# An embedding-lookup tower on one core: lookups for two groups at once, with one half kept in a side buffer

## The chip, the core and the metric

One core of a Trainium2 chip runs the whole program. The metric is the time of one execution in microseconds (us); lower is better. The engines work in parallel, each through its own list of instructions in order: TensorE (PE; PEld is its weight load), VectorE (DVE), ScalarE (ACT), GpSimd (POOL) and SyncE (SP), which here only issues transfers. Semaphores order them.

## What is computed

```python
# 2048 samples, 27 tables of 128 numbers per row; 1000, 1250, 12500 or 125000 rows
e = jnp.stack([tbl_0[ids[:, 0]], ..., tbl_26[ids[:, 26]]], axis=1)       # (2048, 27, 128)
z = jnp.einsum('bfd,bgd->bfg', e, e)[:, _TRIL_I, _TRIL_J]                # 351 pairs per sample
h = jnp.concatenate([z, dense_ctx], axis=1)                              # 367
h = jnp.maximum(h @ W_top1 + b_top1, 0.0)                                # 512
h = jnp.maximum(h @ W_top2 + b_top2, 0.0)                                # 256
y = h @ W_top3                                                           # (2048, 1)
```

## The kernel before

**Groups.** The samples are worked in 8 groups of 256 (`COLS`), each two tiles of 128. For a group, `et` holds the embeddings, transposed: 128 partitions (the embedding's index), 256 samples, 27 tables side by side (so one table's column is written with a step of 27).

**Hot tables** are the small ones, 11 at most, 10 in groups 0 and 3 (`N_HOT`). They lie in SBUF whole, split into a rounded part and a rest (`table_hi`, `table_lo`), in chunks of 128 rows: 8 chunks for each of tables k = 0 to 4, 10 for each of k = 5 to 10. Their rows are looked up by matmul: VectorE makes a one-hot matrix per chunk (`make_one_hots`, L765, 128x256, in a ring of 20), TensorE multiplies it with the chunk of both parts (`look_up`, L515 and L516). Two tables make a fill: one PSUM bank of 512 columns. ScalarE moves it into `et` (`move_hot`, L651). The ids come by broadcast transfers that SP issues into a ring of 6 (`load_hot_ids`), and VectorE makes them relative to a partition's first row (`localise_ids`, L750).

**Cold tables**, the rest (16 or 17), are gathered row by row by GpSimd (L476, one indirect transfer of 128 rows per table and tile) into `rows`, which holds one group; the gather for the next group into a place waits until TensorE has transposed that place (L498). Four transposes make a fill, moved by ScalarE (L639).

**The rest.** `row_pairs` (L531) multiplies each sample's 27 embeddings with each other, in 4 banks per group; ScalarE and VectorE move these in strips (L413), and SP's small transfers complete the layout (`complete_zt`, L368 and L372). Then layer 1 (L544), layer 2 (L562) and layer 3 (L579), with ReLUs on ScalarE (L657, L666).

**The order** is one list, `STEPS`, that all engines follow. In iteration g of it TensorE does the last two banks of pairs of group g-1 between the first lookups of group g, then the transposes of tile 0 among further lookups, then layer 1 of group g-1, pairs banks 0 and 1 of group g with the transposes of tile 1 and layer 2. ScalarE may move the first two lookups of a group (three in group 1) only once all pairs of the former group are done (`is_early`), since `et` has one copy. Fills go round 4 PSUM banks (`FILL_RING`); group 1's first two use the layers' banks. The last group's end is worked by tiles (L554, L571, L587).

Of the kernel before, what the change touches and what calls it, by code (L numbers as in the profile page):

```python
# [18 lines left out]
F32 = mybir.dt.float32  # L19
# [6 lines left out]
P = 128  # L26
BATCH = 2048
FEATURES = 27
DIM = 128
# [6 lines left out]

N_HOT = [10, 11, 11, 10, 11, 11, 11, 11]
MOST_HOT, LEAST_HOT = max(N_HOT), min(N_HOT)
# [38 lines left out]
def order():  # L77


    steps = []  # L80
    for g in range(GROUPS):
        hot = [("hot", g, j) for j in range(len(hot_fills(g)))]
        cold = [[("cold", g, t, j) for j in range(len(cold_fills(g)))] for t in range(GROUP_TILES)]
        b = g - 1
        if g == 0:
            steps += hot[:3] + cold[0] + hot[3:] + [("pairs", g, 0)]
            first_cold = cold[1]
            continue
        if b == 0:
            steps += [hot[0]] + first_cold[:2] + [("pairs", b, 1)] + first_cold[2:]  # L90
            steps += [hot[1], ("pairs", b, 2), hot[2], ("pairs", b, 3)]
        else:
            steps += [hot[0], ("layer3", b - 1), ("pairs", b, 2), hot[1], ("pairs", b, 3), hot[2]]
        steps += cold[0][:2] + [hot[3]] + cold[0][2:4] + hot[4:] + cold[0][4:]
# [75 lines left out]


def one_hot_parts():

    found, chunk = {}, 0
    for step in HOT_FILL:
        k0, n = hot_fills(step[1])[step[2]]
        for k in range(k0, k0 + n):
            for half, (c0, c1) in enumerate(halves(k)):
                found[step, k, half] = len(found), chunk
                chunk += c1 - c0  # L180
    return found


PARTS = one_hot_parts()
PART_ENDS = [first + halves(k)[half][1] - halves(k)[half][0] for (_, k, half), (_, first) in PARTS.items()]


def runs_of(step):

    k0, n = hot_fills(step[1])[step[2]]  # L190
    widths = CHUNKS_OF[k0:k0 + n]
    return [(w, widths.index(w), widths.index(w) + widths.count(w)) for w in sorted(set(widths))]
# [88 lines left out]
def build(nc, ids, ids_hot, tables, dense, w1, w2, vectors_dram, out):  # L281
    with ExitStack() as ctx:
# [105 lines left out]
        def h2_last_psum(t, m):  # L388
            return (mlp_ps, fill_ps)[t][m][:, 0:P]

        def raw_table(k):
            return raw[k % RAW_SLOTS][:, 0:CHUNKS_OF[k] * DIM].rearrange("p (c d) -> p c d", d=DIM)

        def load_hot_ids(engine, step):

            _, g, j = step
            k0, n = hot_fills(g)[j]
            slot = HOT_FILL[step] % IDS_RING
            engine.dma_start(hot_ids[:, slot, 0:n * COLS],
                             ids_hot[g, k0 * COLS:(k0 + n) * COLS].partition_broadcast(P)  # L400
                             ).then_inc(hot_ids_in[slot], 16)
# [16 lines left out]
        def _(sp):  # L418
# [8 lines left out]
            for k in range(MOST_HOT):  # L427
                load_table(k)
                if k == 3:
                    sp.dma_start(ids_sb[:, FEATURES:], ids[:, FEATURES:]).then_inc(ids_in, 16)  # L430
                if k % 2 == 0:
                    load_hot_ids(sp, fills[k // 2])
# [52 lines left out]
        def _(pe):  # L485
# [15 lines left out]
            def look_up(step):  # L501
                _, g, j = step
                k0, n = hot_fills(g)[j]
                bank = fill_bank(step)
                for k in range(k0, k0 + n):
                    if all(N_HOT[i] <= k for i in range(g)):
                        pe.wait_ge(hi_made, k + 1)
                        pe.wait_ge(lo_made, k + 1)
                    to = bank[:, (k0 + n - 1 - k) * COLS:(k0 + n - k) * COLS]
                    for half, (c0, c1) in enumerate(halves(k)):  # L510
                        part, first = PARTS[step, k, half]
                        pe.wait_ge(hot_made, part + 1)
                        for c in range(c0, c1):
                            hot = one_hot[:, (first + c - c0) % ONE_HOT_RING, :]
# [101 lines left out]
        def _(act):  # L616
            def load_weights(step):
                if step[0] == "cold" and step[1:3] == (0, 1) and step[3] < CHUNKS:
                    c = step[3]
                    act.wait_ge(lo_made, MOST_HOT)  # L620
                    act.dma_start(w1_sb[:, c, :], w1[c * P:(c + 1) * P, :]).then_inc(w_in, 16)
                elif step in (("hot", 1, 2), ("hot", 1, 3)):
                    c = K2 // 2 * (step[2] - 2)
# [11 lines left out]
            def move_cold(step):  # L635
# [5 lines left out]
                               ).then_inc(fill_moved, 1)  # L641

            def move_hot(step):
                _, g, j = step
                k0, n = hot_fills(g)[j]
# [84 lines left out]
        def _(dve):  # L730
# [22 lines left out]
            def make_one_hots(step, k):  # L753

                slot = HOT_FILL[step] % IDS_RING
                k0 = hot_fills(step[1])[step[2]][0]
                ids = hot_ids[:, slot, (k - k0) * COLS:(k - k0 + 1) * COLS].bitcast(F32)
                dve.wait_ge(hot_ids_local, localised_through(HOT_FILL[step]))
                for half, (c0, c1) in enumerate(halves(k)):
                    part, first = PARTS[step, k, half]  # L760
                    wait_count(dve, hot_used, parts_in_the_way(first + c1 - c0))

                    wait_count(dve, hot_made, part)
                    for c in range(c0, c1):
                        last = nc.vector.tensor_scalar(one_hot[:, (first + c - c0) % ONE_HOT_RING, :], ids,  # L765
                                                       float(c), None, ALU.is_equal)
# [6 lines left out]
            def tables_of(step):  # L773
                k0, n = hot_fills(step[1])[step[2]]
                return range(k0, k0 + n)
# [83 lines left out]
```

## Time and profile before

| | |
|---|---|
| median of 3 runs | 385.69 us (384.69 to 387.18) |
| the profiled execution: its time | 386.25 us |
| its span, first to last instruction | 384.2 us |
| TensorE busy | 353.2 us, 92% |
| TensorE weight loads | 328.6 us, 86% |
| VectorE busy | 280.3 us, 73% |
| GpSimd busy | 271.7 us, 71% |
| ScalarE busy | 229.5 us, 60% |
| mean granted TensorE clock | 0.996 |

The span is what the rows of the trace cover; some 2 us lie around it. Busy times count an engine's instructions where they overlap only once; an instruction's own duration can be longer than the distance to the next one's start, so a pace is read from starts.

### The profile page before, as it was taken

Reading aid. Unit: us, or ns where it says so; the run is one execution under the profiler, and the core shown is the slowest. Engines: PE = TensorE matmul, PEld = TensorE weight load, DVE = VectorE, ACT = ScalarE, POOL = GpSimd, SP = SyncE. Lnnn points to the kernel's source line nnn. Section 1 sums busy time; section 2 is a strip of 40 time slices with the busy share of each in tenths; the row PEclk is TensorE's granted clock in tenths of the full one; section 3 lists DMA queues with packets and bytes.
Section 4 is the critical chain, followed back from the end, with each engine's and each line's share of the span. In section 5 each row is a group of like instructions: output and inputs, shape, how many; then the busy total and the mean of one; then the engine's idle time right before and its main releaser. Section 6 shows DMA issues by size and latency. Waiting matters only on the chain.

```text
span 384.2 us, 15164 instructions
## 1 busy us (share of the span) xinstructions
PE 353.2 (92%) x6340; PEld 328.6 (86%) x6340; DVE 280.3 (73%) x1060; ACT 229.5 (60%) x496; POOL 271.7 (71%) x283
## 2 busy tenths in 40 slices
PE   0967899988999999999999999999899999999987
PEld 0866888877889989998899989998799988998877
DVE  2999999991679938894779927896578966795620
ACT  3558256662848465763848465773838547584942
POOL 6788777777777777777777777777777777770250
PEclk9998999999999999999999999999999999999999
DMA  7987244334222522225131533225222331120000
GB/s 237 363 281 242 71 137 116 101 94 148 57 81 59 166 86 70 66 64 146 56 81 56 157 79 77 60 69 170 61 77 58 113 95 58 52 57 15 5 14 2
DMA packets 20676, 38.39 MB, mean 100 GB/s; under 512 B 7041, under 2 KB 9537, under 8 KB 20609
## 3 DMA queue, kind: packets, MB, share of 16 engines
q0 software_dynamic: 8800, 17.12, 15.9%
q1 hardware_dynamic: 10688, 18.99, 15.6%
q10 hardware_dynamic: 1120, 1.32, 1.1%
q8 instruction: 50, 0.82, 0.9%
q14 instruction: 18, 0.14, 0.1%
HBM read 36.53 MB, written 0.01 MB: 95 GB/s over the span
## 4 chain that ended last, share of the span: by engine, by line
PE 75%; DVE 13%; issue 4%; SPq 4%; DMA 2%; ACT 0%; DVEq 0%
PE fill_ps L515 20%; PE fill_ps L516 19%; PE pair_ps L531 11%; PE mlp_ps L544 10%; DVE one_hot L765 8%; PE fill_ps L498 7%; PE mlp_ps L562 5%; SPq L372 4%; DVE table_lo L740 2%; DVE work L413 2%; DMA hot_ids<-ids_hot_d 1%; PE mlp_ps L579 1%; PE fill_ps L554 1%; DMA work<-dense_d 1%; DMA hot_ids<-hot_ids 1%
## 5 line engine op out<-in xcount | busy, mean ns | idle before, releaser
L476 POOL DMA_INDIRECT rows<-tbl_d,ids_sb x260 | 263.3, 1013 | 80.2 <-issue 77.7
L765 DVE TENSOR_SCALAR one_hot<-hot_ids 128x256 fp32r<-128x256 f32 x780 | 189.3, 306 | 24.0 <-PE fill_ps L516 12.2
L515 PE MATMUL fill_ps<-one_hot,table_hi 128*128 128x256 f32 x748 | 189.0, 292 | 15.4 <-DVE one_hot L765 14.4
L516 PE MATMUL fill_ps<-one_hot,table_lo 128*128 128x256 f32 x748 | 184.3, 286 | 0.0
L515 PEld LDWEIGHTS fill_ps<-one_hot,table_hi 128*128 128x128 f32 x748 | 145.7, 195 | 17.7 <-issue 14.6
L516 PEld LDWEIGHTS fill_ps<-one_hot,table_lo 128*128 128x128 f32 x748 | 146.0, 195 | 0.2
L413 ACT COPY work<-pair_ps 26x112 f32<-26x112 f32 (+1 forms) x276 | 65.5, 237 | 57.1 <-PE pair_ps L531 54.2
L413 DVE COPY work<-pair_ps 26x112 f32<-26x112 f32 (+1 forms) x172 | 44.4, 258 | 47.9 <-PE pair_ps L531 45.8
L639 ACT COPY et<-fill_ps 128x512 f32<-128x512 f32 (+1 forms) x68 | 74.9, 1238 | 2.4 <-PE fill_ps L498 2.1
L651 ACT COPY et<-fill_ps 128x512 f32<-128x512 f32 (+1 forms) x44 | 49.7, 1164 | 40.9 <-PE fill_ps L516 37.0
L531 PEld LDWEIGHTS pair_ps<-et 128*26 128x26 f32 x4096 | 45.3, 103 | 18.0 <-issue 9.7
L531 PE MATMUL pair_ps<-et 128*26 128x26 f32 x4096 | 54.4, 192 | 5.8 <-ACT et L651 2.0
L544 PE MATMUL mlp_ps<-work,w_sb 128*128 128x256 f32 x168 | 37.8, 381 | 2.5 <-DMA work<-dense_d 2.5
L498 PE MATMUL fill_ps<-ident,rows 128*128 128x128 f32 x260 | 34.9, 276 | 3.7 <-ACT et L651 1.7
L544 PEld LDWEIGHTS mlp_ps<-work,w_sb 128*128 128x128 f32 x168 | 31.3, 190 | 6.7 <-issue 2.7
L498 PEld LDWEIGHTS fill_ps<-ident,rows 128*128 128x128 f32 x260 | 28.7, 141 | 5.1 <-issue 4.5
L750 DVE TENSOR_SCALAR hot_ids<-hot_ids,first_row 128x512 f32<-128x512 int32 (+1 forms) x54 | 24.0, 457 | 7.5 <-DMA hot_ids<-ids_hot_d 6.1
L562 PE MATMUL mlp_ps<-work,w_sb 128*128 128x256 f32 x112 | 26.4, 380 | 0.0
L657 ACT ACTIVATE work<-mlp_ps,vectors 128x256 f32<-128x256 f32 x28 | 11.7, 470 | 24.2 <-PE mlp_ps L544 24.1
L562 PEld LDWEIGHTS mlp_ps<-work,w_sb 128*128 128x128 f32 x112 | 20.3, 190 | 2.3
L372 POOL DMA_DIRECT2D hot_ids<-hot_ids x14 | 7.1, 515 | 20.2 <-ACT hot_ids L413 17.3
L632 ACT CAST table_hi<-work 128x1280 fp32r<-128x1280 f32 (+1 forms) x9 | 10.6, 1173 | 11.9 <-DMA work<-tbl_d 11.9
(41 smaller groups left out, 110.0 us busy)
## 6 DMA issues: line engine op xcount, KB each, us to landing
hot_ids<-ids_hot_d SPq DMA_DIRECT2D x40, 256.0 KB, 3.8
rows<-tbl_d,ids_sb POOLq DMA_INDIRECT x260, 2.7
work<-tbl_d SPq DMA_DIRECT2D x5, 640.0 KB, 4.4
work<-tbl_d SPq DMA_DIRECT2D x4, 512.0 KB, 5.9
w_sb<-w_d ACTq DMA_DIRECT2D x5, 256.0 KB, 3.2
hot_ids<-ids_hot_d SPq DMA_DIRECT2D x6, 128.0 KB
w_sb<-tbl_d SPq DMA_DIRECT2D x1, 640.0 KB, 4.2
w_sb<-tbl_d SPq DMA_DIRECT2D x1, 512.0 KB, 8.6
```

The source lines that it names most:

```text
L413: last = copy(homes_of_pairs[g][STRIP * q:STRIP * q + PAIR_COLS, place(q + 1)[1]:, at:at + BANK_ROWS], frm[:, q::STRIPS, :])
L476: nc.gpsimd.indirect_dma_start(out=rows[:, t, c, :], out_offset=None, in_=tables[f], in_offset=bass.IndirectOffsetOnAxis(ap=ids_sb[:, tile ...
L498: last = nc.tensor.transpose(bank[:, c * P:(c + 1) * P], rows[:, t, c0 + c, :], ident[:, :])
L515: nc.tensor.matmul(to, table_hi[:, CHUNK_AT[k] + c, :], hot, start=(c == 0), stop=False)
L516: last = nc.tensor.matmul(to, table_lo[:, CHUNK_AT[k] + c, :], hot, start=False, stop=(c == CHUNKS_OF[k] - 1))
L531: last = nc.tensor.matmul(pair_ps[bank % 2][32 * s:32 * s + PAIR_COLS, r * PAIR_COLS:(r + 1) * PAIR_COLS], et[:, row, 0:FEATURES - 1], et[ ...
L544: last = nc.tensor.matmul(mlp_psum(m), w1_sb[:, c, m * P:(m + 1) * P], zt[g][:, c, :], start=(c == 0), stop=(c == CHUNKS - 1))
L562: last = nc.tensor.matmul(mlp_ps[m][:, 0:COLS], w2_sb[:, c, m * P:(m + 1) * P], h1[:, c, :], start=(c == 0), stop=(c == K2 - 1))
L639: nc.scalar.copy(et[:, t * P:(t + 1) * P, c0:c0 + n].rearrange("p r f -> p f r"), fill_psum(step)[:, 0:n * P].rearrange("p (f r) -> p f r" ...
L651: nc.scalar.copy(et[:, :, slot:slot + n].rearrange("p r f -> p f r"), fill_psum(step)[:, 0:n * COLS].rearrange("p (f r) -> p f r", f=n)).t ...
L750: nc.vector.tensor_scalar(ids.bitcast(F32), ids, first_row[:, n:n + 1], None, ALU.subtract).then_inc(hot_ids_local, 1)
L765: last = nc.vector.tensor_scalar(one_hot[:, (first + c - c0) % ONE_HOT_RING, :], ids, float(c), None, ALU.is_equal)
```

## The change

Lookups of tables cover the samples of two groups at once, 512 columns, so that a chunk's weights are loaded once for both. An odd group looks up tables 5 to 10 for itself and the next, an even one tables 0 to 4; group 0 looks up its own ten, group 1 also tables 0 to 4 for itself alone, group 7 tables 5 to 8 for itself alone. The half that belongs to the next group is moved into a new buffer `park`, and from there into `et` when `et` is free, ahead of the moves of that group's lookups. The hot tables per group become 10, 11, 11, 11, 11, 11, 11, 9; the last group gathers 18 per tile, and group 3 sixteen. The ring of one-hots has 24 places of 256 columns (12 wide ones), made and handed on in three parts per wide table; the ring of ids has 5. `y_row` moves into spare space, and the scratch in SBUF for descriptors of GpSimd's transfers is set to 4096 bytes per partition.

```diff
-N_HOT = [10, 11, 11, 10, 11, 11, 11, 11]
+N_HOT = [10, 11, 11, 11, 11, 11, 11, 9]
...
-IDS_RING = 6
-ONE_HOT_RING = 20
+IDS_RING = 5
+ONE_HOT_RING = 24
...
+HALF = MOST_HOT // 2
...
 def hot_fills(g):
-    return [(k, min(2, N_HOT[g] - k)) for k in range(0, N_HOT[g], 2)]
+
+    ours = range(HALF, MOST_HOT) if g % 2 else range(HALF)
+    if g == 0:
+        return [(k, min(2, N_HOT[0] - k), 1) for k in range(0, N_HOT[0], 2)]
+    if g == GROUPS - 1:
+        return [(k, min(2, N_HOT[g] - k), 1) for k in range(HALF, N_HOT[g], 2)]
+    both = [(k, 1, 2) for k in ours]
+    return both + ([(k, min(2, HALF - k), 1) for k in range(0, HALF, 2)] if g == 1 else [])
+
+
+def parked(g):
+
+    return [k for k, _, groups in hot_fills(g - 1) if groups == 2] if g > 0 else []
+
+
+def unparked_with(step):
+
+    _, g, j = step
+    each = -(-len(parked(g)) // len(hot_fills(g)))
+    return range(j * each, min((j + 1) * each, len(parked(g))))
...
+def parts(k, groups):
+
+    n = CHUNKS_OF[k]
+    return ((0, 3), (3, 6), (6, n)) if groups == 2 else halves(k)
...
-        y_row = sb("y_row", [1, COLS])
-
-        work = sb("work", [P, max(SLOTS + K2 + M2, (RAW_SLOTS - 1) * MAX_CHUNKS * DIM // COLS), COLS])
+        park = sb("park", [P, MOST_HOT - HALF, COLS])
+
+        work = sb("work", [P, max(SLOTS + K2 + M2 + 1, (RAW_SLOTS - 1) * MAX_CHUNKS * DIM // COLS), COLS])
...
-                    to = bank[:, (k0 + n - 1 - k) * COLS:(k0 + n - k) * COLS]
-                    for half, (c0, c1) in enumerate(halves(k)):
-                        part, first = PARTS[step, k, half]
+                    at = 0 if groups == 2 else k0 + n - 1 - k
+                    to = bank[:, at * COLS:(at + groups) * COLS]
+                    for i, (c0, c1) in enumerate(parts(k, groups)):
+                        part, first = PARTS[step, k, i]
...
             def move_hot(step):
                 _, g, j = step
-                k0, n = hot_fills(g)[j]
-                slot = ORDER.index(HOT[k0 + n - 1])
-
+                k0, n, groups = hot_fills(g)[j]
                 if j == 0:
                     wait_count(act, pair_full, g * PAIR_BANKS)
+                for at in unparked_with(step):
+                    if at == 0:
+                        act.wait_ge(fill_moved, 1 + EMPTIED["hot", g - 1, len(parked(g)) - 1])
+                    nc.scalar.copy(et[:, :, slot_of(parked(g)[at])], park[:, at, :]).then_inc(unparked, 1)
                 act.wait_ge(hot_used, parts_through(step))
-                nc.scalar.copy(et[:, :, slot:slot + n].rearrange("p r f -> p f r"),
-                               fill_psum(step)[:, 0:n * COLS].rearrange("p (f r) -> p f r", f=n)
-                               ).then_inc(fill_moved, 1)
+                if groups == 2:
+                    nc.scalar.copy(et[:, :, slot_of(k0)], fill_psum(step)[:, 0:COLS])
+                    wait_count(act, unparked, unparked_through(step))
+                    nc.scalar.copy(park[:, j, :], fill_psum(step)[:, COLS:2 * COLS]).then_inc(fill_moved, 1)
...
-    nc = bacc.Bacc("TRN2", target_bir_lowering=False, num_devices=1)
+    nc = bacc.Bacc("TRN2", target_bir_lowering=False, num_devices=1, dynamic_dma_scratch_size=4096)
```

How ScalarE's list changes in group 7, between its last strips of pairs into `work` (group 6's) and its first into `hot_ids` (group 7's). Before:

```order
L413 COPY work<-pair_ps 26x6x16 x2
L651 COPY et<-fill_ps 128x2x256 x2
L686 COPY y_row<-mlp_ps 1x128
L687 COPY y_row<-mlp_ps 1x128
L651 COPY et<-fill_ps 128x2x256
L639 COPY et<-fill_ps 128x4x128 x2
L651 COPY et<-fill_ps 128x2x256
L639 COPY et<-fill_ps 128x4x128 x2
L651 COPY et<-fill_ps 128x2x256
L651 COPY et<-fill_ps 128x256
L413 COPY hot_ids<-pair_ps 26x7x16 x2
```

With the change (L699 is the move out of `park`, L706 a pair of tables, L681 a cold fill):

```order
L454 COPY work<-pair_ps 26x6x16 x2
L699 COPY et<-park 128x256 x3
L706 COPY et<-fill_ps 128x2x256
L699 COPY et<-park 128x256 x2
L706 COPY et<-fill_ps 128x2x256
L741 COPY work<-mlp_ps 1x128
L742 COPY work<-mlp_ps 1x128
L681 COPY et<-fill_ps 128x4x128 x4
L681 COPY et<-fill_ps 128x2x128
L454 COPY hot_ids<-pair_ps 26x7x16 x2
```

Two moves of lookups are left of six, five moves out of `park` stand ahead of them, and the cold fills of tile 0, five now, come one after another.

In group 6, an even one, from the strips to the first cold fills. Before:

```order
L413 COPY work<-pair_ps 26x6x16 x2
L651 COPY et<-fill_ps 128x2x256 x2
L686 COPY y_row<-mlp_ps 1x128
L687 COPY y_row<-mlp_ps 1x128
L651 COPY et<-fill_ps 128x2x256
L639 COPY et<-fill_ps 128x4x128 x2
```

With the change (L702 is the move of the group's own half, L704 that into `park`):

```order
L454 COPY work<-pair_ps 26x6x16 x2
L699 COPY et<-park 128x256 x2
L702 COPY et<-fill_ps 128x256
L704 COPY park<-fill_ps 128x256
L699 COPY et<-park 128x256 x2
L702 COPY et<-fill_ps 128x256
L704 COPY park<-fill_ps 128x256
L741 COPY work<-mlp_ps 1x128
L742 COPY work<-mlp_ps 1x128
L699 COPY et<-park 128x256 x2
L702 COPY et<-fill_ps 128x256
L704 COPY park<-fill_ps 128x256
```

Each of the first three lookups now has four moves instead of one.

## Rows read from the trace of the kernel before

**Rows 1.** The page: busy time, then the chain that ended last, by line.
```profile
PE 353.2 (92%) x6340; PEld 328.6 (86%) x6340; DVE 280.3 (73%) x1060; ACT 229.5 (60%) x496; POOL 271.7 (71%) x283
...
PE fill_ps L515 20%; PE fill_ps L516 19%; PE pair_ps L531 11%; PE mlp_ps L544 10%; DVE one_hot L765 8%; PE fill_ps L498 7%; PE mlp_ps L562 5%; SPq L372 4%; DVE table_lo L740 2%; DVE work L413 2%; DMA hot_ids<-ids_hot_d 1%; PE mlp_ps L579 1%; PE fill_ps L554 1%; DMA work<-dense_d 1%; DMA hot_ids<-hot_ids 1%
```

**Rows 2.** The chain in order of time: start us, us, what, count.
```profile
66.90 1.21 DVE one_hot L765 x5
...
85.29 2.42 DMA work<-dense_d
87.84 5.42 PE mlp_ps L544 x24
...
308.24 5.18 PE mlp_ps L544 x24
...
353.12 1.27 PE pair_ps L531 x83
354.38 1.90 PE fill_ps L498 x16
```

**Rows 3.** Timeline of TensorE inside a lookup: start us, us, instruction; 13 starts apart.
```profile
102.39 0.29 PE L515 MATMUL fill_ps<-one_hot,table_hi 128*128 128x256 f32 x1
...
103.94 0.28 PE L516 MATMUL fill_ps<-one_hot,table_lo 128*128 128x256 f32 x1
```

**Rows 4.** Groups of instructions by form: count, busy us, mean ns, idle before.
```profile
L476 POOL DMA_INDIRECT rows<-tbl_d,ids_sb x260 | 263.3, 1013 | 80.2 <-issue 77.7 <-PE fill_ps L498 1.2 <-DMA ids_sb<-ids_d 1.2
L765 DVE TENSOR_SCALAR one_hot<-hot_ids 128x256 fp32r<-128x256 f32 x780 | 189.3, 306 | 24.0 <-PE fill_ps L516 12.2 <-DVE one_hot L765 0.5
...
L750 DVE TENSOR_SCALAR hot_ids<-hot_ids,first_row 128x512 f32<-128x512 int32 x32 | 16.5, 515 | 7.0 <-DMA hot_ids<-ids_hot_d 6.1
...
L750 DVE TENSOR_SCALAR hot_ids<-hot_ids,first_row 128x256 f32<-128x256 int32 x22 | 7.5, 372 | 0.5
...
L651 ACT COPY et<-fill_ps 128x256 f32<-128x256 f32 x6 | 4.0, 668 | 7.0 <-PE fill_ps L516 7.0
```

**Rows 5.** Timeline of TensorE: the last pairs of group 6.
```profile
332.31 1.83 PE L531 MATMUL pair_ps<-et 128*26 128x26 f32 x128
```

**Rows 6.** Timeline of ScalarE around the fronts of groups 6 and 7.
```profile
310.87 0.84 ACT L657 ACTIVATE work<-mlp_ps,vectors 128x256 f32<-128x256 f32 x2 [1.92 <-PE mlp_ps L544]
...
334.50 1.99 ACT L413 COPY work<-pair_ps 26x112 f32<-26x112 f32 x8 [1.50 <-PE pair_ps L531]
336.51 2.28 ACT L651 COPY et<-fill_ps 128x512 f32<-128x512 f32 x2
338.56 0.33 ACT L686 COPY y_row<-mlp_ps 1x128 f32<-1x128 f32 x1
338.90 0.26 ACT L687 COPY y_row<-mlp_ps 1x128 f32<-1x128 f32 x1
...
355.50 4.27 ACT L639 COPY et<-fill_ps 128x512 f32<-128x512 f32 x4
```

**Rows 7.** Timeline of GpSimd: the first gather, two in between, the last.
```profile
2.85 1.16 POOL L476 DMA_INDIRECT rows<-tbl_d,ids_sb  x1 [1.22 <-DMA ids_sb<-ids_d]
...
28.16 2.22 POOL L476 DMA_INDIRECT rows<-tbl_d,ids_sb  x1 [0.31 <-issue]
...
137.14 0.94 POOL L476 DMA_INDIRECT rows<-tbl_d,ids_sb  x1 [0.30 <-issue]
...
344.08 1.02 POOL L476 DMA_INDIRECT rows<-tbl_d,ids_sb  x1 [0.30 <-issue]
```

**Rows 8.** Timeline of VectorE: a subtraction in group 0, one-hots in group 2.
```profile
28.09 1.48 DVE L740 TENSOR_TENSOR table_lo<-work,table_hi 128x1280 fp32r<-128x1280 f32 x1
...
119.85 5.23 DVE L765 TENSOR_SCALAR one_hot<-hot_ids 128x256 fp32r<-128x256 f32 x20
```

**Rows 9.** The page's transfers: KB each where fixed, median us from issue to landing.
```profile
hot_ids<-ids_hot_d SPq DMA_DIRECT2D x40, 256.0 KB, 3.8
rows<-tbl_d,ids_sb POOLq DMA_INDIRECT x260, 2.7
```

More of the change, by code:

```diff
@@ L92, in order @@
         else:
-            steps += [hot[0], ("layer3", b - 1), ("pairs", b, 2), hot[1], ("pairs", b, 3), hot[2]]
-        steps += cold[0][:2] + [hot[3]] + cold[0][2:4] + hot[4:] + cold[0][4:]
+            steps += [hot[0], ("layer3", b - 1), ("pairs", b, 2), hot[1], ("pairs", b, 3)] + hot[2:3]
+        steps += cold[0][:2] + hot[3:4] + cold[0][2:4] + hot[4:] + cold[0][4:]
         layer1 = [("layer1", b, m) for m in range(HIDDEN1 // P)]
@@ L169, in halves @@
     return (0, n // 2), (n // 2, n)
+def parts(k, groups):
+    n = CHUNKS_OF[k]
+    return ((0, 3), (3, 6), (6, n)) if groups == 2 else halves(k)
 def one_hot_parts():
-    found, chunk = {}, 0
+    found, place, ends = {}, 0, []
     for step in HOT_FILL:
-        k0, n = hot_fills(step[1])[step[2]]
+        k0, n, groups = hot_fills(step[1])[step[2]]
         for k in range(k0, k0 + n):
-            for half, (c0, c1) in enumerate(halves(k)):
[L179 to L185, printed above, removed]
+            for part, (c0, c1) in enumerate(parts(k, groups)):
+                found[step, k, part] = len(found), place
+                place += (c1 - c0) * groups
+                ends.append(place)
+    return found, ends
+PARTS, PART_ENDS = one_hot_parts()
 def runs_of(step):
-    k0, n = hot_fills(step[1])[step[2]]
+    k0, n, groups = hot_fills(step[1])[step[2]]
+    if groups == 2:
+        return [(CHUNKS_OF[k0], 0, 2)]
     widths = CHUNKS_OF[k0:k0 + n]
@@ L200, in parts_through, with parts_through_table @@
     return max(number for (s, _, _), (number, _) in PARTS.items() if s == step) + 1
+def parts_through_table(k):
+    return sum(len(parts(i, 1)) for i in range(min(k + 1, N_HOT[0])))
 def parts_in_the_way(end):
@@ L310, in build @@
         low_cols = [home[:, 0:LOW_SLOTS, :] for home in homes_of_pairs]
+        y_row = work[0:1, SLOTS + K2 + M2, :]
         h1, h2 = work[:, SLOTS:SLOTS + K2, :], work[:, SLOTS + K2:SLOTS + K2 + M2, :]
@@ L336, in build @@
         fill_moved = sem("fill_moved")
+        unparked = sem("unparked")
         pair_full = sem("pair_full")
@@ L389, in h2_last_psum, with one_hot_at @@
             return (mlp_ps, fill_ps)[t][m][:, 0:P]
+        def one_hot_at(place, groups):
+            at = place % ONE_HOT_RING
+            return one_hot[:, at:at + groups, :].rearrange("p a b -> p (a b)")
         def raw_table(k):
@@ L430, in _ @@
                     sp.dma_start(ids_sb[:, FEATURES:], ids[:, FEATURES:]).then_inc(ids_in, 16)
-                if k % 2 == 0:
+                if k % 2 == 0 and k // 2 < IDS_RING:
                     load_hot_ids(sp, fills[k // 2])
@@ L508, in look_up @@
                         pe.wait_ge(lo_made, k + 1)
-                    to = bank[:, (k0 + n - 1 - k) * COLS:(k0 + n - k) * COLS]
-                    for half, (c0, c1) in enumerate(halves(k)):
-                        part, first = PARTS[step, k, half]
+                    at = 0 if groups == 2 else k0 + n - 1 - k
+                    to = bank[:, at * COLS:(at + groups) * COLS]
+                    for i, (c0, c1) in enumerate(parts(k, groups)):
+                        part, first = PARTS[step, k, i]
                         pe.wait_ge(hot_made, part + 1)
                         for c in range(c0, c1):
-                            hot = one_hot[:, (first + c - c0) % ONE_HOT_RING, :]
+                            hot = one_hot_at(first + (c - c0) * groups, groups)
                             nc.tensor.matmul(to, table_hi[:, CHUNK_AT[k] + c, :], hot, start=(c == 0), stop=False)
@@ L755, in make_one_hots @@
                 slot = HOT_FILL[step] % IDS_RING
-                k0 = hot_fills(step[1])[step[2]][0]
-                ids = hot_ids[:, slot, (k - k0) * COLS:(k - k0 + 1) * COLS].bitcast(F32)
+                k0, _, groups = hot_fills(step[1])[step[2]]
+                ids = hot_ids[:, slot, (k - k0) * COLS:(k - k0 + groups) * COLS].bitcast(F32)
                 dve.wait_ge(hot_ids_local, localised_through(HOT_FILL[step]))
-                for half, (c0, c1) in enumerate(halves(k)):
-                    part, first = PARTS[step, k, half]
-                    wait_count(dve, hot_used, parts_in_the_way(first + c1 - c0))
+                for i, (c0, c1) in enumerate(parts(k, groups)):
+                    part, first = PARTS[step, k, i]
+                    wait_count(dve, hot_used, parts_in_the_way(first + (c1 - c0) * groups))
                     wait_count(dve, hot_made, part)
                     for c in range(c0, c1):
-                        last = nc.vector.tensor_scalar(one_hot[:, (first + c - c0) % ONE_HOT_RING, :], ids,
+                        last = nc.vector.tensor_scalar(one_hot_at(first + (c - c0) * groups, groups), ids,
                                                        float(c), None, ALU.is_equal)
@@ L833 @@
     ids_np = np.asarray(inputs["ids"])
-    hot_np = by_tile(ids_np[:, HOT]).reshape(MOST_HOT, GROUPS, COLS).transpose(1, 0, 2).reshape(GROUPS, MOST_HOT * COLS)
+    by_table = by_tile(ids_np[:, HOT])
+    hot_np = np.zeros((len(HOT_FILL), 2 * COLS), ids_np.dtype)
+    for (_, g, j), row in HOT_FILL.items():
+        k0, n, groups = hot_fills(g)[j]
+        hot_np[row, :n * groups * COLS] = by_table[k0:k0 + n, g * COLS:(g + groups) * COLS].reshape(-1)
     ids = dram("ids_d", ids_np.reshape(P, TILES * FEATURES))
```

24 lines of the change are left out of this document (15 added, 9 removed).

## Prediction, made before the changed kernel was run

> **What bounds the kernel now.** I read the page first. TensorE is busy for 353 of 384.2 us, and most of the chain that ended last is its matmuls, with lookups (L515, L516) alone two fifths [rows 1]. The granted clock, 0.996 on the mean, is at its upper level, 2.4 GHz. Then the chain in order of time, for landmarks [rows 2]. I call "front" the first layer-1 matmul of a group: 87.84 us in group 1, 308.24 in group 6. The first pair matmul of group 7 starts at 353.12, so 44.9 us follow the front of group 6, and 31.1 more lead to the end.
>
> A second engine runs almost as tightly. GpSimd issues 260 gathers, mean 1.013 us [rows 4], each with 0.30 us ahead of it, from 2.85 to 345.10 us without a real wait [rows 7]. A gather has landed 2.7 us after issue [rows 9]. So the last lands near 346.8, and TensorE comes for its tile at 354.4 [rows 2], right behind the first pairs: some 7 us to spare.
>
> **The lookups.** Inside a lookup TensorE starts a matmul every (103.94 − 102.39)/13 = 0.119 us [rows 3]; a chunk of a table (hi and lo) costs 0.238. No row shows a 512-column one-pass matmul. Bounds: it takes twice 0.119 (no gain), or what a layer-1 matmul instruction takes, which has a weight load of the same 128x128 ahead of it and two passes over 256 columns: 5.18/24 = 0.216 [rows 2]. I take 0.216, as that row streams as many column-cycles behind one load. So 512-wide matmuls, 600 of them (300 chunks x 2), cost 0.216 where pairs cost 0.238: 13.4 us less in all. The Trainium skill, "TensorE: Matmul & The Clock Gate" (Wait — 56ns, not 53.3ns?), puts back-to-back matmuls at N/2.4 GHz plus 2.5 ns, 215.7 ns at N = 512; by it the 256-wide ones should take 109, where the row has 119, so the gain would be only 1.5 us if both followed it, and the row decides.
>
> VectorE: a 256-wide one-hot is 0.306 us long and one follows another every 0.26 (5.23/20) [rows 4, 8]. Width 512 is not shown for it; L750 grows from 372 to 515 ns for 256 elements more [rows 4], so I take 0.26 + 0.14 = 0.40 per 512-wide one against 0.432 on TensorE. The bound above, 2 x 0.26, would hold TensorE back by 0.09 per chunk, 26 us over 300; the L750 row, same engine and same kind of operation, speaks against it.
>
> **Work per group.** Before: 100 chunks per group, 90 in groups 0 and 3. After: even groups 2, 4, 6 look up 40 chunks for two groups, odd 3, 5 look up 60; group 1 does 60 double and 40 single; group 7 only 40 single. At the paces above: even 80 x 0.216 = 17.3 us, odd 25.9, group 1 25.9 + 9.5 = 35.5, group 7 9.5, against 23.8 before.
>
> **What ScalarE gets.** A moved pair of tables costs 1.04 to 1.06 us at pace (2.28 for two, 4.27 for four), pair strips 1.99, output 0.6 [rows 6]. A 256-wide move is 0.668 alone [rows 4]; two 256-wide activations take 0.84, so one adds 0.37 [rows 6]. Those are the bounds for a move into or out of `park`, which no row shows; I take 0.5 for a move into `et` and 0.4 into `park` (plain rows). So a double table costs 0.9, and each parked one 0.5 again: 33 of them. In even groups each of the first three lookups brings two: 1.9 us, 2.1 with the wait on `unparked`.
>
> Where it shows: after the last pairs of the former group (call that T) ScalarE is behind with strips (0.36 + 1.99 = 2.35 us), then moves lookups 0 and 1. Four fill banks. TensorE goes on with lookup 2 (16 x 0.216 = 3.5 us) and transposes (0.43 per fill); the second transpose needs lookup 0 moved (T + 4.6), lookup 3 needs lookup 1 moved (T + 6.7) where TensorE would be at T + 4.4. With 0.4 more for the last lookup's bank, which waits for a transposed fill, an even group loses 2.65 us; between 1.3 and 4 by the bounds. Odd groups (one unparking a lookup, lookups of 4.3 us) lose 0.3.
>
> **Front to front.** From 87.84 to 308.24 are 220.4 us, groups 2 to 6, 490 chunks = 116.8 us. New: 220.4 − 116.8 + 3 x 17.3 + 2 x 25.9 + 3 x 2.65 + 2 x 0.3 − 0.2 (a cold table less in group 3, two tiles) = 215.6. Group 1's front: 87.84 + 11.6 of lookups − 2.5 (it waits for the completing DMAs until 87.7; the added lookups cover them) − 2.4 (my estimate of the waits for one-hots in group 1, where the chain lies on VectorE [rows 2], and which a faster VectorE takes away) + 1.0 of bank waits = 95.5. So group 6's front is at 311.1 (308.24 before): the front moves 3 us back, because group 1 has done group 2's work.
>
> **Group 7.** Here that should come back: 14.3 us less of lookups. From front to T were 334.14 − 308.24 = 25.9 us [rows 2, 5]; now 27.8, as lookups 0 and 1 are 40 single chunks, not 32. After T there is no lookup left to hide ScalarE: it does strips 2.35, three unparkings and a pair 2.56, two and a pair 2.06, output 0.58, four cold moves 4.24 and a short one 0.5, 0.2 of tail: 12.5 us, and the pairs wait for all. Before, T to pairs took 19.0. So pairs start 40.3 after the front, not 44.9: of 14.3 us ScalarE leaves 4.6. The rest, 31.1, plus 0.8 for a fifth cold fill of tile 1, which needs a bank back. End: 311.1 + 40.3 + 31.9 = **383.3 us** of span. Against the profiled execution's span of 384.2 that is −0.9; its own time was 386.25 and the median 385.69, so the median becomes **384.8**.
>
> **The gathers on the same clock.** 262, two more in the last group: the last is issued at 344.08 + 2 x 1.28 = 346.6, landed at 349.3; TensorE needs it at 311.1 + 40.3 + 1.3 + 1.9 = 354.6. 5 us of room. Other buffers keep more. The id ring of five and the smaller descriptor scratch I cost at nothing: a lookup takes 3.5 to 4.3 us, five are held, and ids land in 3.8 [rows 9]; nothing in the profile waits for room to issue a gather; if either were short, gathers or one-hots would show new waits.
>
> **Rivals.**
> *A, ScalarE keeps up.* Park moves at 0.37: the even groups lose 1.3 each and group 7 gives 1 us more; front at 307, pairs at 346, end 378. The floor is then the gathers: landed 349.3, and transposes end 27.9 us before the end (354.38 + 1.90 = 356.28 of 384.2 [rows 2]): 377.3, a time of 379. For it: 256-wide activations at 0.37. Against: `et` is written with a stride, which the 0.668 shows. Chance 0.25, of which 0.2 counts as faster by over 1%.
> *B, late gathers, the slower side.* With VectorE idle or on PSUM copies a gather takes 0.94; beside one-hots 1.02; one that met the 1.48 us subtraction at 28.09 took 2.22 [rows 7, 8]. So a gather waits for the VectorE instruction it meets. With 0.449 us instead of 0.306 the wait grows from 0.08 to between 0.12 (in proportion) and 0.25 (as 1.28 for 1.48: length less 0.2). About 140 gathers meet one-hots: 5 to 24 us later. It decides from 5 us on; at 12 us the last lands at 361, the end is 389.2, a time of 391. Against: TensorE's 0.432 per chunk leaves VectorE gaps. Chance 0.2, of which 0.15 is slower by over 1%.
> The Trainium skill, "SBUF — State Buffer" (SBUF: two separate sides), says that a VectorE instruction in a two-port mode locks GpSimd out, descriptor writing included, until it ends; by that rule longer one-hots mean longer gathers, and the 2.22 us row agrees.
> *C, no gain from width.* TensorE at 0.238: 13.4 us come back, 396.7 of span, a time near 398; at half of it 391. (VectorE at 2 x 0.26 would cost the more.) Against: the layer-1 row. Chance 0.08, slower.
> *D, the forecast,* 382 to 388. Chance 0.47.
>
> **Numbers.** What a measurement here can tell from no change is about 1%, 3.9 us: 381.8 to 389.5. Faster 0.22 (A, and a little of D), same 0.54, slower 0.24 (B, C). The range leaves out C's far end and B's: 379 to 391.5.
>
> **What would show it.** 512-wide matmuls starting 0.216 apart; VectorE's 512-wide one-hots 0.38 to 0.42 apart; TensorE waits on ScalarE's moves of lookups 0 and 1 in groups 2, 4, 6 and not in 3, 5; group 6's front at 309 to 313; 12 us of almost idle TensorE ahead of group 7's pairs, released by a cold move; gathers at 1.02 to 1.06 us ending near 348. Wrong would be: gathers over 1.1 us beside one-hots and transposes of the last tile waiting for them, or a front of group 6 ahead of 307.

## The result, and the profile after

The changed kernel takes 390.84 us (median of 10 runs, 388.92 to 391.42), the kernel before 386.09 in the same comparison: ratio 1.0111, 95% interval 1.0086 to 1.0136. Forecast were 384.8 us and no measurable difference; the time lies in the forecast range of 379 to 391.5, but the kernel is slower, by 4 to 5 us, which had a chance of 0.24. A median here is of all runs of a kernel and a ratio of its fast ones, as an execution over 1.5% above the fastest of its kernel is in a slow state.

The page after, in its busy times and granted clock (tenths of full speed in 40 slices), for [rows 1]:

```profile
span 389.1 us, 13628 instructions
...
PE 348.4 (90%) x5722; PEld 293.8 (76%) x5722; DVE 249.6 (64%) x740; ACT 238.0 (61%) x559; POOL 277.5 (71%) x285
...
PEclk9998999999999999999999999999999999995999
```

VectorE is busy for 31 us less, weight loads for 35 less, TensorE for only 5 less, and the clock falls in one slice near the end. As in the prediction, a "front" is the first layer-1 matmul of a group. The landmarks in the chain in order of time (start us, us, what), for [rows 2]:

```profile
98.20 5.18 PE mlp_ps L586 x24
...
226.98 5.45 PE mlp_ps L586 x24
...
316.36 5.45 PE mlp_ps L586 x24
...
352.19 4.70 ACT et L681 x5
356.94 1.77 PE pair_ps L573 x127
358.71 2.91 PE fill_ps L539 x18
```

Group 6's front is at 316.36 (308.24 before), group 7's pairs start 40.6 us behind it (44.9), and 32.2 us (31.1) follow to the end: +8.1, −4.3, +1.1, together the 4.9 by which the span grew. Forecast were +2.9, −4.6, +0.8. So the two last steps of the sum came out near their sizes, and the front is 5.3 us later than forecast.

The timeline of TensorE in a wide lookup shows the pace, for [rows 3]:

```profile
207.64 0.39 PE L557 MATMUL fill_ps<-one_hot,table_hi 128*128 128x512 f32 x1
...
209.68 0.39 PE L558 MATMUL fill_ps<-one_hot,table_lo 128*128 128x512 f32 x1
```

Nine starts in 2.04 us are 0.227 each (0.228 over some 280 of them between 100 and 250 us), not the 0.216 of the forecast. The groups by form, for [rows 4]:

```profile
L820 DVE TENSOR_SCALAR one_hot<-hot_ids 128x512 fp32r<-128x512 f32 x300 | 118.4, 449 | 30.9 <-PE fill_ps L558 22.7 <-issue 3.7
...
L558 PEld LDWEIGHTS fill_ps<-one_hot,table_lo 128*128 128x128 f32 x450 | 87.8, 195 | 10.4
...
L702 ACT COPY et<-fill_ps 128x256 f32<-128x256 f32 x31 | 22.2, 715 | 20.9 <-PE fill_ps L558 20.6
L699 ACT COPY et<-park 128x256 f32<-128x256 f32 x33 | 21.8, 747 | 0.1
...
L704 ACT COPY park<-fill_ps 128x256 f32<-128x256 f32 x31 | 14.3, 463 | 0.0
```

VectorE's wide one-hot is 0.449 us long, and it waits for TensorE. Then ScalarE ahead of group 7's pairs (timeline), for [rows 6]:

```profile
344.86 1.99 ACT L454 COPY work<-pair_ps 26x112 f32<-26x112 f32 x8 [2.79 <-PE pair_ps L573]
346.88 1.71 ACT L699 COPY et<-park 128x256 f32<-128x256 f32 x3
348.61 1.17 ACT L706 COPY et<-fill_ps 128x512 f32<-128x512 f32 x1
349.55 1.25 ACT L699 COPY et<-park 128x256 f32<-128x256 f32 x2
350.57 1.24 ACT L706 COPY et<-fill_ps 128x512 f32<-128x512 f32 x1
351.57 0.33 ACT L741 COPY work<-mlp_ps 1x128 f32<-1x128 f32 x1
351.91 0.26 ACT L742 COPY work<-mlp_ps 1x128 f32<-1x128 f32 x1
352.19 4.70 ACT L681 COPY et<-fill_ps 128x512 f32<-128x512 f32 x5
```

From the last pairs of group 6 (end 344.50) to those of group 7 pass 12.4 us, and ScalarE works without a gap from 344.86 on; 12.5 were forecast. TensorE is nearly idle there, and the windows (us, then busy us of PE, PEld, DVE, ACT, POOL with counts, granted clock, DMA share, GB/s) show what follows:

```profile
345.00:350.00 5.00, 0.60 (x6) 0.39 (x5) 2.62 (x9) 4.87 (x13) 3.78 (x5) 1.00 0.19 54
350.00:356.00 6.00, 2.64 (x10) 1.50 (x10) 0.00 (x0) 5.96 (x9) 1.01 (x2) 0.51 0.12 32
356.00:361.00 5.00, 4.06 (x142) 4.01 (x143) 2.08 (x9) 3.03 (x8) 0.00 (x0) 0.57 0.06 15
361.00:389.00 28.00, 24.44 (x526) 21.37 (x524) 8.35 (x32) 15.93 (x46) 7.63 (x15) 1.00 0.04 7
```

TensorE was busy for 0.6 of the first 5 us at a granted clock of 1.00; in the next 6 the clock is near half, the lower level of 1.2 GHz, and still is for most of group 7's first pairs and transposes: 1.77 and 2.91 us, against 1.27 and 1.90 in [rows 2]. Two more transposes are 0.2 of that.

GpSimd (timeline), for [rows 7]:

```profile
213.63 0.95 POOL L517 DMA_INDIRECT rows<-tbl_d,ids_sb  x1 [0.30 <-issue]
214.88 1.09 POOL L517 DMA_INDIRECT rows<-tbl_d,ids_sb  x1 [0.31 <-issue]
...
350.37 0.94 POOL L517 DMA_INDIRECT rows<-tbl_d,ids_sb  x1 [0.30 <-issue]
```

Beside wide one-hots a gather takes 1.09 us, not 1.02; the last is issued at 350.4 where 346.6 was forecast. With the page's median of 3.0 us to landing it is there at 353.4, and TensorE comes for its tile at 358.7.

### The profile page after: what moved, and what is told of

Its sections match the earlier page's. It is cut to its first block, busy times and chain, and to the rows that moved or that the text cites. A ratio compares the mean times of both kernels' runs of the same rounds, so it can differ in the third digit from the quotient of the medians.

```text
span 389.1 us, 13628 instructions
## 1 busy us (share of the span) xinstructions
PE 348.4 (90%) x5722; PEld 293.8 (76%) x5722; DVE 249.6 (64%) x740; ACT 238.0 (61%) x559; POOL 277.5 (71%) x285
## 3 DMA queue, kind: packets, MB, share of 16 engines
q0 software_dynamic: 8864, 17.25, 16.1%
## 4 chain that ended last, share of the span: by engine, by line
PE 70%; ACT 7%; SPq 7%; DVE 6%; DMA 5%; issue 3%; DVEq 0%; ACTq 0%
PE fill_ps L557 16%; PE fill_ps L558 15%; PE pair_ps L573 13%; PE mlp_ps L586 10%; SPq L411 6%; PE fill_ps L539 6%; PE mlp_ps L604 5%; DVE one_hot L820 4%; ACT et L681 2%; DMA hot_ids<-ids_hot_d 2%; DMA work<-dense_d 1%; ACT work L454 1%; DMA work<-tbl_d 1%; PE mlp_ps L557 1%; ACT et L699 1%
## 5 line engine op out<-in xcount | busy, mean ns | idle before, releaser
L517 POOL DMA_INDIRECT rows<-tbl_d,ids_sb x262 | 269.0, 1027 | 80.7 <-issue 79.3
L820 DVE TENSOR_SCALAR one_hot<-hot_ids 128x512 fp32r<-128x512 f32 (+1 forms) x470 | 158.9, 396 | 35.7 <-PE fill_ps L558 24.0
L557 PE MATMUL fill_ps<-one_hot,table_hi 128*128 128x512 f32 (+1 forms) x450 | 158.6, 366 | 18.8 <-DVE one_hot L820 14.3
L558 PE MATMUL fill_ps<-one_hot,table_lo 128*128 128x512 f32 (+1 forms) x450 | 153.9, 355 | 0.0
L557 PEld LDWEIGHTS fill_ps<-one_hot,table_hi 128*128 128x128 f32 x450 | 87.7, 195 | 32.4 <-issue 15.2
L558 PEld LDWEIGHTS fill_ps<-one_hot,table_lo 128*128 128x128 f32 x450 | 87.8, 195 | 10.4
L681 ACT COPY et<-fill_ps 128x512 f32<-128x512 f32 (+2 forms) x68 | 73.5, 1224 | 3.2 <-PE fill_ps L539 2.8
L573 PEld LDWEIGHTS pair_ps<-et 128*26 128x26 f32 x4096 | 45.1, 104 | 20.7 <-issue 12.4
L539 PE MATMUL fill_ps<-ident,rows 128*128 128x128 f32 x262 | 37.8, 286 | 9.8 <-ACT et L706 7.8
L702 ACT COPY et<-fill_ps 128x256 f32<-128x256 f32 x31 | 22.2, 715 | 20.9 <-PE fill_ps L558 20.6
L699 ACT COPY et<-park 128x256 f32<-128x256 f32 x33 | 21.8, 747 | 0.1
```

The lines of the kernel that those rows point to most:

```text
L517: nc.gpsimd.indirect_dma_start(out=rows[:, t, c, :], out_offset=None, in_=tables[f], in_offset=bass.IndirectOffsetOnAxis(ap=ids_sb[:, tile ...
L539: last = nc.tensor.transpose(bank[:, c * P:(c + 1) * P], rows[:, t, c0 + c, :], ident[:, :])
L573: last = nc.tensor.matmul(pair_ps[bank % 2][32 * s:32 * s + PAIR_COLS, r * PAIR_COLS:(r + 1) * PAIR_COLS], et[:, row, 0:FEATURES - 1], et[ ...
L681: nc.scalar.copy(et[:, t * P:(t + 1) * P, c0:c0 + n].rearrange("p r f -> p f r"), fill_psum(step)[:, 0:n * P].rearrange("p (f r) -> p f r" ...
L699: nc.scalar.copy(et[:, :, slot_of(parked(g)[at])], park[:, at, :]).then_inc(unparked, 1)
L820: last = nc.vector.tensor_scalar(one_hot_at(first + (c - c0) * groups, groups), ids, float(c), None, ALU.is_equal)
```

## Experiments

Each stands as a diff against the kernel named, shortened where it has dots. The kernel before took 386.63 us beside E1 to E4, 387.94 beside E5 to E8 and 387.12 beside E9 to E11, against 386.09 beside the changed kernel; so experiments of different sets are compared by their ratios.

**E1: the wide matmuls cut in two**, all else as in the changed kernel.

```diff
-  nc.tensor.matmul(to, table_hi[...], hot, ...)
-  last = nc.tensor.matmul(to, table_lo[...], hot, ...)
+  for table in (table_hi, table_lo):
+      first_one = c == 0 and table is table_hi
+      width = groups * COLS if first_one else COLS
+      for w in range(0, groups * COLS, width):
+          last = nc.tensor.matmul(to[:, w:w + width], table[...], hot[:, w:w + width], ...)
```

> The changed kernel with each 512-column lookup matmul issued as two of 256 columns over the same one-hots (the first of a table stays whole), so 1140 more matmuls and weight loads, and nothing else. Theory W (the wide ones start every 0.228 us in the changed kernel's trace against 0.119 for 256 columns, so width saves 0.010 us a chunk part): about 6 us slower than the changed kernel, near 396 us. Rival (width saves 0.022 as forecast, and something else in the chain ate it): 12 to 13 us slower, near 403. Rival (width saves nothing): 390 to 392.

Measured: 398.19 us, ratio to before 1.0291 (1.0244 to 1.0338), 7.4 us over the changed kernel (7 by the ratios). Its timeline has pairs of halves 0.24 us apart:

```profile
114.66 0.40 PE L561 MATMUL fill_ps<-one_hot,table_hi 128*128 128x256 f32 x2
114.89 0.40 PE L561 MATMUL fill_ps<-one_hot,table_lo 128*128 128x256 f32 x2
115.13 0.40 PE L561 MATMUL fill_ps<-one_hot,table_hi 128*128 128x256 f32 x2
```

Width does save something, nearer the 6 us of W than the 13 of its rival, which had the forecast's pace.

**E7: bf16 instead of fp32r** for the two parts of the tables and the one-hots; the looked-up values then have two bf16 parts.

```diff
-F32R = mybir.dt.float32r
+F32R = mybir.dt.bfloat16
...
-  nc.vector.tensor_tensor(table_lo[:, at, :], raw_table(k), table_hi[:, at, :].bitcast(F32), ...)
+  nc.vector.tensor_tensor(table_lo[:, at, :], raw_table(k), table_hi[:, at, :], ...)
```

> The changed kernel with tables' two parts and one-hots in bf16 instead of fp32r (the looked-up values are kept to two bf16 parts). A probe of the matmul's pace. Theory F (the 0.0125 to 0.015 us over the column time belongs to fp32r operands, their weight loads or reads): 512 columns start every 0.216 us and 256 every 0.109 us, some 10 us of matmuls less, of which groups 1 to 6 show 8: 381 to 384 us. Rival (the surplus belongs to any single-pass matmul with its own weight load): 0.228 as before, 390 to 391 us.

Measured: 384.72 us, ratio 0.9922 (0.9884 to 0.9960), 0.7 above the range expected and 7 us under the changed kernel by the ratios. Timeline of TensorE:

```profile
207.86 0.38 PE L557 MATMUL fill_ps<-one_hot,table_hi 128*128 128x512 bf16 x1
...
209.80 0.38 PE L558 MATMUL fill_ps<-one_hot,table_lo 128*128 128x512 bf16 x1
```

Its groups by form, and the front of group 6 in its chain:

```profile
L558 PEld LDWEIGHTS fill_ps<-one_hot,table_lo 128*128 128x128 bf16 x450 | 44.8, 100 | 33.6 <-issue 1.1
```

```profile
309.20 5.45 PE mlp_ps L586 x24
```

1.94 us for nine starts are 0.216, exactly the pace that the forecast gave to fp32r, a weight load takes 0.100 instead of 0.195, and the front is 7.2 us earlier, 2.6 of them by group 1's front. VectorE's wide one-hots are no shorter (0.452 us for 0.449), so the gain is TensorE's. That the time is now almost the 384.8 of the forecast is in part luck: the 256-wide matmuls are quicker too, which it did not assume. The layer-1 matmul, from which the 0.216 was taken, does not stand for an fp32r one of 512 columns.

**E2: VectorE moves the parked rows** (33 moves leave ScalarE).

```diff
+                    wait_count(pe, unparked, ...)
...
-                for at in unparked_with(step):
-                    ...
-                    nc.scalar.copy(et[:, :, slot_of(parked(g)[at])], park[:, at, :]).then_inc(unparked, 1)
...
                     move_pairs(dve, g, bank, ...)
+                    if bank == PAIR_BANKS - 1 and g < LAST and parked(g + 1):
+                        ...
+                        for at, k in enumerate(parked(g + 1)):
+                            nc.vector.tensor_copy(et[:, :, ORDER.index(HOT[k])], park[:, at, :]).then_inc(unparked, 1)
```

> The changed kernel with the 33 moves out of park made by VectorE, after its strips of the former group's last pairs. Theory (ScalarE's chain ahead of group 7's pairs is the cost that keeps the last group's saved lookups from showing): those pairs start about 3 us earlier after group 6's front (37.6 instead of 40.6), and the bank waits of 1.1 us in groups 2, 4 and 6 go: 384 to 387 us. Rival (VectorE's one-hots come late instead, or the gathers hold the last tile): no more than 1 us less.

Measured: 388.34 us, ratio 1.0041 (1.0011 to 1.0070), 2.5 us under the changed kernel; 384 to 387 had been expected. ScalarE's list is shorter and group 7's pairs follow its end (timelines of ScalarE and TensorE):

```profile
346.11 2.22 ACT L703 COPY et<-fill_ps 128x512 f32<-128x512 f32 x2
...
348.73 4.69 ACT L682 COPY et<-fill_ps 128x512 f32<-128x512 f32 x5
```

```profile
353.47 0.73 PE L574 MATMUL pair_ps<-et 128*26 128x26 f32 x44 [2.77 <-ACT et L682]
```

37.7 us behind the front (315.77), as expected, and the lower clock again: two of the saved 2.9 us arrive. In groups 2, 4 and 6 almost nothing comes: the front of group 6 is only 0.6 earlier, since it now waits 1.18 us for the completing DMAs. That wait is in the changed kernel too:

```profile
226.98 4.37 PE L586 MATMUL mlp_ps<-work,w_sb 128*128 128x256 f32 x19 [0.24 <-DMA work<-dense_d]
...
316.36 0.92 PE L586 MATMUL mlp_ps<-work,w_sb 128*128 128x256 f32 x3 [0.82 <-DMA work<-dense_d]
```

An even group's lookups no longer cover the 15 us between the former group's last pairs and its completed layout, so in groups 4 and 6, behind the last pairs, neither ScalarE's waits nor TensorE's pace is what ends last.

**E5: nothing parked into the last group**; group 6 looks up tables 0 to 4 for itself, group 7 all nine.

```diff
     if g == GROUPS - 1:
-        return [(k, min(2, N_HOT[g] - k), 1) for k in range(HALF, N_HOT[g], 2)]
+        return [(k, min(2, N_HOT[g] - k), 1) for k in range(0, N_HOT[g], 2)]
+    if g == GROUPS - 2:
+        return [(k, min(2, HALF - k), 1) for k in range(0, HALF, 2)]
```

> The changed kernel, but group 6 looks up tables 0 to 4 for itself alone and group 7 all nine for itself alone, so nothing is parked into the last group; 80 matmuls of 512 columns become 160 of 256, and 9.5 us of matmuls move from group 6 to group 7. Theory (the lookups that group 6 does ahead leave group 7's TensorE idle behind ScalarE): group 6's front comes 8 to 9 us earlier (307 to 308), the pairs of group 7 about 41 to 42 us behind it (covered by lookups, as in the kernel before with the new counts), TensorE's clock does not fall there: 382 to 385 us. Rival (the last gathers hold it): they land near 353.5, which with the 27.9 us behind them is a span of 381.5; not slower than 384 by it. Rival (the cost lies in the groups before): 389 or more.

Measured: 395.02 us, ratio 1.0169 (1.0086 to 1.0253). The theory and the rival of the gathers missed; the time is that of the last rival, 389 or more. By its interval the kernel is slower than the one before and not told apart from the changed one. The idle time ahead of group 7's pairs is gone, but it has moved to group 6 and met the DMAs there:

```profile
314.92 2.50 PE L588 MATMUL mlp_ps<-work,w_sb 128*128 128x256 f32 x5 [5.18 <-DMA work<-dense_d]
```

```profile
358.11 1.30 PE pair_ps L575 x83
...
363.28 2.20 issue
...
365.79 4.47 PE mlp_ps L588 x12
```

The front, expected at 307 to 308, is only 1.4 us earlier than in the changed kernel: it comes 15.1 us behind the last pairs (299.85), as it did there (15.5), however little is looked up between. The pairs follow 43.2 us behind it for 40.6, with the clock down through the wait (0.50) and 7.16 us for a layer 1 that took 5.45. The last 35.5 us, for 32.2, hold 2.2 for which the profile names no releaser and 4.47 for a half of layer 1 that took 2.79. What the 2.2 are stays open. **E6** is the same with VectorE moving the parked rows.

> The same with the moves out of park made by VectorE. Theory: the bank waits of 1.1 us in the even groups go, nothing else is bound by them: 1 to 3 us under the kernel with group 7 alone. Rival (the gathers hold the end): no difference.

Measured: 395.45 us, ratio 1.0215 (1.0155 to 1.0275), no difference, the number of the rival but not its cause: TensorE waits for no gather in its trace, and 8.5 us for the completing DMAs at group 6's front.

**E11: halves of equal chunks**, on top of E2, with 11 hot tables in the last group.

```diff
-N_HOT = [10, 11, 11, 11, 11, 11, 11, 9]
+N_HOT = [10, 11, 11, 11, 11, 11, 11, 11]
...
-HALF = MOST_HOT // 2
+HALF = MOST_HOT // 2 + 1
...
-        park = sb("park", [P, MOST_HOT - HALF, COLS])
+        park = sb("park", [P, HALF, COLS])
```

> The changed kernel with halves of equal chunks (tables 0 to 5 and 6 to 10, 50 chunks each), 11 hot tables in the last group (50 single chunks there) and the moves out of park on VectorE. Theory (in even groups of the changed kernel the front waits for the completing DMAs, 15 us behind the last pairs, in odd ones it does not, so uneven halves waste time): all groups some 44 us from front to front, no wait for DMAs at a front, group 6's front at 313 to 315 and the end at 384 to 386 of span, 386 to 388 us. Rival (unevenness costs nothing): as with VectorE moving parked rows, 388.3.

Measured: 385.87 us, ratio 0.9963 (0.9933 to 0.9992), just under the range expected; E2's ratio was 1.0041. Fronts in the chain are 43 to 44 us apart (40.3 and 48.1 by turns in E2), with 0.2 us of waits for DMAs at them:

```profile
225.73 5.18 PE mlp_ps L587 x24
...
269.43 5.18 PE mlp_ps L587 x24
...
313.58 5.18 PE mlp_ps L587 x24
```

So uneven halves cost some 3 us, as the theory had it. With even ones this kernel is just ahead of the one before, but so is the kernel before with the rings and the scratch alone (E8, 0.9949): that wide lookups win anything is not shown. E4 shows how little the last group's count does.

**E4: 11 hot tables in the last group** of the changed kernel, nothing else (the `N_HOT` line of E11).

> The changed kernel with 11 hot tables in the last group (two more looked up there, 4.8 us of matmuls, two fewer gathers per tile, four cold fills per tile). Theory (TensorE idles some 12 us ahead of group 7's pairs because ScalarE is the chain there): the added lookups lie in that idle time, one short cold move (0.5) goes and one pair move (1.0) comes: within 1 us of the changed kernel ahead of the pairs, and 0.8 less behind them; 389 to 391 us. Rival (TensorE is the bound there too): 4 us slower, 395.

Measured: 391.50 us, ratio 1.0123 (1.0075 to 1.0170), 0.7 over the changed kernel, as the theory had it: 4.8 us of added lookups lie in TensorE's idle time.

**E3: the new counts alone**, in the kernel before (its `N_HOT` line with the new numbers).

> The kernel before with the new counts of hot tables per group alone (11 in group 3, 9 in group 7, 18 cold ones in group 7). Ten chunks more in group 3 (+2.4 us) and 20 fewer in group 7 (-4.8 us), but two more gathers in a group whose last gather had 7 us to spare, and a fifth cold fill per tile. Theory: the last group is not bound by lookups alone, so the gain there is partly lost: -1 to +2 us against before. Rival (TensorE alone counts): -2.4 us.

Measured: 383.94 us, ratio 0.9946 (0.9911 to 0.9981), 2.7 us faster. The rival was right. From its chain:

```profile
309.28 5.18 PE mlp_ps L544 x24
...
350.14 1.30 PE pair_ps L531 x83
```

Group 7's pairs start 40.9 us behind the front (44.9 before, 40.6 in the changed kernel). So the 4.3 us that the changed kernel gains there are what the new counts give without any parking: it has 40 chunks fewer to look up in group 7 than this one, and gets almost nothing for them.

**E8: the rings, the spare-space row and the scratch alone**, in the kernel before (`IDS_RING` 5, `ONE_HOT_RING` 24, `y_row` in `work`, scratch 4096).

> The kernel before with the rings and the scratch of the changed one alone (24 one-hots, 5 ids, y_row in spare space, 4096 bytes of descriptor scratch). Forecast: no cost, 385 to 387 us. Rival: ids or descriptors come late, and gathers or one-hots show waits they did not have, 388 or more.

Measured: 385.56 us against 387.94, ratio 0.9949 (0.9916 to 0.9982): no cost, a small gain that I did not expect. Its cause stays open. With the longer ring VectorE waits 5.2 us for TensorE to free one-hots, for 12.2 before, but TensorE waits no less for VectorE's (16.3 us for 14.4).

**E9: both**, the fastest version in fp32r.

> The kernel before with both small parts of the change: the new counts of hot tables and the rings, spare-space row and scratch. If the two gains seen apart (ratios 0.9946 and 0.9949) add up: 0.989 to 0.991, 382 to 383 us. Rival (the gains are one and the same slack, or the differences of chips): 0.994 to 0.996.

Measured: 383.23 us against 387.12, ratio 0.9917 (0.9879 to 0.9954). Group 7's pairs start 40.4 us after the front, on time without parking, and at the full clock:

```profile
87.37 5.42 PE mlp_ps L544 x24
...
308.90 5.18 PE mlp_ps L544 x24
...
349.25 1.27 PE L531 MATMUL pair_ps<-et 128*26 128x26 f32 x128 [1.03 <-ACT et L639]
```

This is the changed kernel without wide lookups and parking, and the two differ by some 7.5 us by their ratios. The changed one reaches group 1's front 10.8 us later, having looked up half of group 2 as well. From there to group 6's front it wins back only 3.4 us (218.2 for 221.5), although its lookups there are 10.2 us shorter (480 matmuls at 0.228 against 1000 at 0.120): 4.9 are waits (3.8 on moves into `park`, 1.1 on the DMAs) where this kernel has 0.7, and the rest was not placed. In group 7 it wins nothing.

**E10: E9 in bf16**, lookups 256 wide.

> The same with tables' parts and one-hots in bf16, lookups 256 wide. A matmul could start every 0.109 us, a chunk every 0.218, but VectorE makes a 256-wide one-hot every 0.23 to 0.26 us. Theory (VectorE holds narrow lookups as soon as TensorE is quicker than 0.24 a chunk; wide lookups are what frees it): a chunk stays at 0.23 to 0.25, no more than 6 us less than in fp32r. Rival (TensorE alone sets the pace): 1540 matmuls x 0.011 = 17 us less.

Measured: 381.51 us, ratio 0.9868 (0.9810 to 0.9925), 1.7 under E9 with intervals that overlap, so within the 6 of the theory and far from the 17 of the rival. But matmuls start every 0.110 us (some 700 of them), so VectorE does not hold them inside a run, as the theory said it would. Waits, longest first (engine, line, releaser: us, times, longest):

```profile
PE fill_ps L515 <- DVE one_hot L765: 19.1, 16, 9.8
...
PEld fill_ps L498 <- DMA rows<-tbl_d,ids_sb: 4.8, 2, 2.8
...
PE fill_ps L498 <- DMA rows<-tbl_d,ids_sb: 4.3, 2, 2.5
```

TensorE now waits for gathers, which it did in no other kernel here but for 0.2 us in E7. For one-hots it waits 16 times, 19.1 us in all, for 7 times and 16.1 us in E9. How much of the missing gain is the gathers' and how much VectorE's stays open.

## Why the prediction was wrong

- **The pace of the wide matmuls: too small in the sum, and this is the step that failed.** I took 0.216 us from the layer-1 row; fp32r at 512 columns starts every 0.228 (profile). Over 600 matmuls that is 7.4 us of matmul time, against a net miss of 5.3 at group 6's front; E7, with 0.216, has this front 7.2 us earlier. The layer-1 row had the weight load's shape right and, if its pace is read as two passes over 256 columns, the column count, but not the operands' type. What happened lies near half of rival C's excess (391), to which I gave a chance of 0.08, where the bounds 0.216 and 0.238 deserved a centre between them. The 215.7 ns of the Trainium skill, "TensorE: Matmul & The Clock Gate" (Wait — 56ns, not 53.3ns?), agree with bf16 (0.216 in E7) and not with fp32r (0.228).
- **The waits in even groups: too long, and in part in the wrong place.** Forecast were 2.65 us for ScalarE's moves in each, 8.6 with the odd groups; lookup 3 waited 1.1 (3.4 us in three waits on moves into `park`, 0.4 more in group 6). In its place, fronts of groups 4 and 6 waited 0.24 and 0.82 for the completing DMAs. I had counted these DMAs only where they were a gain, in group 1, and not as a floor of 15 us under the light groups. From group 1's front to group 6's the pace adds 5.9, the shorter waits take 4.7 and the DMAs add 1.1: 2.3 of the 2.6 us by which this stretch missed. That the longer pace was largely offset here, and the time stayed inside the range, is luck. The same floor explains E5's front.
- **Group 1's front: 98.2 for 95.5**, the other 2.7 of the 5.3 us. Of these 1.5 is the pace (120 matmuls) and 0.9 was there when the first pairs started (48.14 for 47.21).
- **ScalarE ahead of group 7's pairs: right.** 12.4 us for 12.5, pairs 40.6 after the front for 40.3; E2 shortens it by 2.9 and E4 hides lookups in it. Moves out of `park` are paced about 0.6 where 0.5 was taken, a group's own half 0.45 and those into `park` 0.35. But I booked the 4.6 us gained here to the whole change; E3 shows that the new counts alone give 4.0.
- **The tail: right in sum (32.2 for 31.9), by another cause in part.** The clock's fall in the idle time adds about 1.3 us; I had looked only at its level before. The 0.8 for a fifth cold fill's bank did not show: two transposes are 0.2, and the pairs behind them have no wait. That the sum came out is luck.
- **The gathers: right that they do not end last here, the size off.** They were slowed by 3.7 us at the end, rival B's mechanism at less than its near edge, with 5 us of room forecast and 5 found. The Trainium skill, "SBUF — State Buffer" (SBUF: two separate sides), has GpSimd locked out, and unable to write descriptors, while a VectorE instruction in a two-port mode runs. 1.02 us beside instructions of 0.306 and 1.09 beside 0.449 agree in direction; no run here shows in which mode the one-hots run.
- **VectorE at 512: right.** 0.449 us long, as the L750 row gave it; it waits for TensorE.
- **Rings and scratch at nothing: right in that they cost nothing** (E8). The new counts, costed only inside group 7 and the gathers, are worth 2.7 us by themselves (E3): the rest of the change costs 6 to 7 us against E3's kernel. That comparison, with the small edits made first, was not in the forecast.

## What to carry to other kernels

Price a new matmul by a row of the same operand type as well as the same width, and where both bounds are open, put the forecast between them. Before work is moved from one stage to its neighbour, list for both which waits the work has been covering (here 15 us of small DMAs and 12 us of ScalarE's moves, and the clock that falls in the idle time): what leaves a stage is worth only what is left above the next floor. Test the small edits of a change by themselves; here the two smallest were the ones that paid.

## What the runs showed of the hardware

- An fp32r matmul of 128x128 weights starts 0.119 us after the last at 256 columns and 0.228 at 512; in bf16 0.110 and 0.216. The surplus of fp32r, 9 and 12 ns, is at these two widths nearly the same per matmul and not in proportion to columns; its weight load shows 0.195 us against 0.100. Whether load or stream makes it was not separated.
- In the changed kernel TensorE was busy for 0.6 of 5 us and for 2.64 of the next 6; the granted clock was 1.00 in the first stretch, 0.51 in the second and 0.57 over the 5 us behind them, in which it was busy for 4.06. E9, whose longest wait there was 1.03 us, kept 1.00.
- A gather beside one-hots of 0.306 us mostly takes 1.02 us, beside 0.449 us mostly 1.09, and 0.94 with VectorE at rest (the last gather).
